# Gelu as tanh and polynomial on GpSimd, the MLP over three pairs of steps, values in runs of four

## The chip, the cores and the metric

The kernel runs on one core of one Trainium2 chip. The metric is device microseconds of one execution, the median of several runs. Engines: TensorE (PE; PEld is its weight load), VectorE (DVE), ScalarE (ACT), GpSimd (POOL), SyncE (SP, which issues the DMAs).

## The reference

A perceiver block over 16 batches of 64 rows of 256, in three residual parts. The first is cross attention to 1601 context rows per batch, with a temperature per head that a small MLP finds from the scores:

```
qk = einsum("bhqd,bhkd->bhqk", Q, K)            # 16 heads of 16
scores = qk / sqrt(16)
probs = softmax(scores)
feats = [mean(scores), mean(max(scores)), mean(var(probs))]     # per batch and head
hidden = gelu(feats @ w1.T + b1, approximate=False)             # 3 -> 64
hidden = gelu(hidden @ w2.T + b2, approximate=False)            # 64 -> 64
t = exp(clip(hidden @ w3.T + b3))                               # 64 -> 1
out = softmax(qk / (2 t)) @ V @ Wo.T + bo
```

The second part is a layer norm, a convolution of three taps, a gated linear recurrence along the rows and projections. The third is a feed forward net of width 704 whose inputs and weights are quantized to FP4 in blocks of 16. All is fp32.

## The kernel before

A slot is one batch: 32 steps, one for each unit of first scores (8 head pairs by 4 chunks of some 400 context rows). All engines walk the same steps in program order and meet at semaphores. TensorE works in pairs of steps: in an even step it does the scores of two units (`scores`, L704), two units of second products for the batch before (`scores2`, L725 and L735: 28 units, S2_AT says in which steps), and the products with the values of two units (`values`, L752); in most odd steps comes a projection of keys or values for the next batches (`project`, L658 for keys, L665 for values; PJ_PLAN). Step lists of a slot wrap: the second products of batch b start in step 14 of slot b and end in the first steps of slot b+1.

For a unit of first scores VectorE takes the maximum (`maxima`, negm), ScalarE the exponential (`exp1`, ering, three buffers), VectorE sums and squares (`sums`, est). TensorE's scores of unit u wait for the exponential of u-3. For a unit of second products ScalarE takes the exponential into a ring of NPR buffers (`exp2`, pring), which the values read.

When all units of a batch are through, in the next slot, VectorE makes its statistics in four parts (`statistics`, STATS_AT, lines 1406 to 1458): parts 0 and 1 end in fm, the features. Then comes the MLP: TensorE's three products (`temperature`, MLP_AT; L684, L687, L689, into tlp), ScalarE's Gelu behind the first two (`gelu`, L1024, with the bias), and VectorE's clip, ScalarE's exponential (L1123, C_AT) and VectorE's part 3, which scales the queries for the second products. ScalarE's Gelu needs another function table than its exponentials. Steps 38 and 39 of S2_AT are left free for it, and one exponential (S2_EARLY) is drawn ahead.

The rest of the block (tiles of two batches) hangs on the steps as a tail: `tail(s, pos)` with positions T_AT, 96 positions over three slots. The first slot of a tile's last third has s.last set: odd batches from 5 on. There the hidden rows are quantized in ten operations (`quantize`, L466 to L488): 0 to 3, 5 and 6 on VectorE (QUANT_AT), 4 and 7 to 9 on GpSimd (QUANT_POOL_AT), each waiting for the one before; positions 64, 65 and 68 are steps 0, 1 and 4 of such a slot.

GpSimd otherwise makes the low half of each context block (L1264, behind `split_context`, CTX_AT), sums keys (`key_sums`, L1250) and does pieces of the tail.

Of the kernel before, what the change touches and what calls it, by code (L numbers as in the profile page):

```python
# [12 lines left out]
P = 128  # L13
# [31 lines left out]
NPR = 5  # L45
# [13 lines left out]
def unit1(u):  # L59
# [7 lines left out]
PJ_PLAN = [(1, ("k", 4, 0)), (3, ("v", 4, 0)), (5, ("k", 5, 0)), (9, ("v", 5, 0)), (11, ("k", 6, 0)),  # L67
           (12, ("v", 6, 0)), (13, ("m",)), (17, ("k", 0, 1)), (19, ("v", 0, 1)), (21, ("k", 1, 1)), (23, ("v", 1, 1)),
# [10 lines left out]
S1_P = [0, 1, 2, 3, 4, 5, 6, 7, 2, 3, 0, 1, 4, 5, 6, 7] + 2 * list(range(NPAIR))  # L79
# [9 lines left out]
for _n, _w in [("bq", 2), ("bk", 2), ("bv", 2), ("b1", 1), ("b2", 1), ("b3", 1), ("ln_g", 2), ("ln_b", 2),  # L89
# [15 lines left out]
SETUP_HALVES = SETUP_KV + 4  # L105
# [164 lines left out]
def build(nc, t, q_dram, out):  # L270
    ctx = ExitStack()
    with ctx:
# [20 lines left out]
        w1m = sb("w1m", [P, 3, DH])  # L293
        fm = sb("fm", [P, 3, 2, NPAIR])
        w2s = sb("w2s", [DH, P])
        w3b = sb("w3b", [DH, P])
# [49 lines left out]
        hid = sb("hid", [DH, 2, H])  # L346
# [82 lines left out]
        mlp_full, mlp_free = sem("mlp_full"), sem("mlp_free")  # L429
        sc = sem("sc")  # L430
# [88 lines left out]
        def _(sp):  # L519
# [18 lines left out]
            for w, n in ((blockmask, "blockmask"), (w2s, "w2"), (w3b, "w3b")):  # L538
                sp.dma_start(w[:, :], t[n]).then_inc(consts_in, 16)
# [73 lines left out]
        def _(pe):  # L613
# [56 lines left out]
            def temperature(s, n):  # L670

                need(pe, mlp_free, s.lin(N_MLP, n - N_MLP))
                if n == 0:
                    need(pe, sc, s.lin(SC_N, SC_VAR - SC_N))
                    if s.last:
                        need(pe, td, s.last.td("up1"))
                    if s.tail and s.r == 2:
                        need(pe, ta, s.ta("g1"))
                    if s.has(3, 3):
                        pe.wait_ge(wt_out, WT_USES)  # L680
                    if s.b == 2:
# [301 lines left out]
        def _(act):  # L983
# [38 lines left out]
            def gelu(s, n):  # L1022
# [93 lines left out]
            def slot(s):  # L1116
                plan = {step: (use, what) for step, use, what in s.plan()}
                for step in range(STEPS):
                    if s.has(1, B) and step == GELU_AT + 1:
                        gelu(s, 1)  # L1120
# [4 lines left out]
                    if s_.has(1, B) and v < S2U and not s_.drains() and v != S2_EARLY:  # L1125
# [25 lines left out]
                    if step == GELU_AT and s.prev().has(1, B):  # L1151
                        exp2(s.prev(), S2_EARLY)
                    if s.has(1, B) and step == GELU_AT:
                        gelu(s, 0)
# [42 lines left out]
        def _(pool):  # L1197
            nc.gpsimd.memset(powh[:, :], -0.5)
            nc.gpsimd.memset(epst[:, :], EPS).then_inc(setup_pool, 1)
# [39 lines left out]

            def key_sums(s, use, what):  # L1240
# [36 lines left out]
            def last_tile(s):  # L1277
# [20 lines left out]
                tail(s.last, 68)  # L1298
# [8 lines left out]
        def _(dve):  # L1307
# [38 lines left out]
            c(nc.vector.tensor_scalar(halves[:, 4:6], cols[:, COL["bq"][0]:COL["bq"][0] + 2], 0.25, None, ALU.mult), False)  # L1346
            assert c.n == SETUP_HALVES
# [16 lines left out]
            for f, k in enumerate((1.0 / (SQ * SK), -1.0 / SQ, 1.0 / SQ)):  # L1364
                c(nc.vector.tensor_scalar(w1m[:, f, :], w1b[:, f, :], k, None, ALU.mult), False)
# [258 lines left out]
            def last_tile(s):  # L1624
# [63 lines left out]
                tail(s.last, 68, s)  # L1688
# [94 lines left out]
```

## Time and profile before

| what | value |
|---|---|
| runs | 1212.34, 1214.36, 1218.31 us, median 1214.36 |
| profiled execution: span, first to last instruction | 1213.1 us |
| TensorE busy | 1101.5 us (91%) |
| VectorE, ScalarE, GpSimd busy | 812.4 (67%), 765.5 (63%), 406.0 us (33%) |
| TensorE's mean granted clock | 0.897 of full |

The page gives no time for the profiled execution but its span, which lies among the runs' times. A busy TensorE counts a matmul from its start to its modelled end, so it can be busy at either clock.

### The profile page before, as it was taken

The numbers are of one execution on the slowest core, as the hardware profiler recorded it, in microseconds if no ns is written. First come the engines' busy times: TensorE is split into PE (matmuls) and PEld (weight loads), VectorE is DVE, ScalarE is ACT, GpSimd is POOL, SyncE is SP. The second block draws the span as 40 slices with busy tenths as digits, with TensorE's granted clock in tenths as the row PEclk, the third lists the DMA queues.
The fourth block names the chain that finished last, engine by engine and source line by source line (L and its number), as shares of the span: only waits on it lengthen the run. The fifth ranks groups of instructions, "written<-read, shape, count | busy, mean of one in ns | idle before, by whom it ended". The sixth has DMA issues, their size and how long they took to land.

```text
span 1213.1 us, 39205 instructions
## 1 busy us (share of the span) xinstructions
PE 1101.5 (91%) x14964; PEld 892.8 (74%) x14964; DVE 812.4 (67%) x2128; ACT 765.5 (63%) x1547; POOL 406.0 (33%) x420
## 2 busy tenths in 40 slices
PE   3867799999999999999999999999999999999864
PEld 3535587878888787878878797878787887867743
DVE  4467667566776776677777776577667777578245
ACT  2434576776766676767766776667767676766521
POOL 2268352223232331433232332333143233331223
PEclk9968798987979897989999898989889898989787
DMA  4610010201010111102010111102020100000000
GB/s 132 193 29 27 23 37 4 61 11 42 19 44 21 36 29 28 37 2 54 11 45 20 37 29 29 36 4 61 2 54 11 45 20 19 3 2 6 8 2 9
DMA packets 46812, 38.85 MB, mean 32 GB/s; under 512 B 14576, under 2 KB 46000, under 8 KB 46640
## 3 DMA queue, kind: packets, MB, share of 16 engines
q1 hardware_dynamic: 46640, 36.41, 11.1%
q8 instruction: 125, 2.05, 0.7%
q14 instruction: 47, 0.39, 0.1%
HBM read 34.30 MB, written 2.10 MB: 30 GB/s over the span
## 4 chain that ended last, share of the span: by engine, by line
PE 75%; DVE 12%; issue 5%; ACT 4%; DMA 2%; POOL 1%; SPq 1%; DVEq 0%; ACTq 0%; POOLq 0%
PE pjp L665 14%; PE s1p L704 14%; PE s2p L735 13%; PE pjp L658 12%; PE pvp L752 8%; DVE est L1392 3%; DVE negm L1386 2%; PE tlp L848 2%; PE tlp L866 1%; PE tlp L787 1%; ACT ering L1045 1%; PE tlp L842 1%; PE s2p L725 1%; PE s2p L645 1%; PE tlp L809 1%
## 5 line engine op out<-in xcount | busy, mean ns | idle before, releaser
L1386 DVE TENSOR_REDUCE negm<-s1p 128x1 f32<-128x400 f32 (+1 forms) x512 | 289.8, 566 | 199.1 <-PE s1p L704 196.6
L1045 ACT ACTIVATE ering<-s1p,negm 128x400 f32<-128x400 f32 (+1 forms) x512 | 303.8, 597 | 118.6 <-DVE negm L1386 112.2
L1056 ACT ACTIVATE pring<-s2p 128x512 f32<-128x512 f32 x427 | 240.8, 565 | 148.1 <-PE s2p L735 145.1
L704 PE MATMUL s1p<-kt,qbd 32*128 32x400 f32 (+1 forms) x1024 | 305.2, 608 | 28.1 <-ACT ering L1045 26.1
L1392 DVE BATCH_NORM_STATS2 est<-ering 128x6 f32<-128x400 f32 (+1 forms) x512 | 290.7, 568 | 19.6 <-ACT ering L1045 19.6
L735 PE MATMUL s2p<-q2bd,kt 32*128 32x128 f32 (+1 forms) x3192 | 244.6, 285 | 0.0
L735 PEld LDWEIGHTS s2p<-q2bd,kt 32*128 32x128 f32 (+1 forms) x3192 | 233.3, 194 | 5.8
L658 PE MATMUL pjp<-cr,wkv 128*128 128x256 f32 (+1 forms) x1344 | 192.4, 295 | 29.7 <-DVE vt L1358 19.2
L1264 POOL TENSOR_TENSOR cr<-stage,cr 128x512 fp32r<-128x512 f32 (+1 forms) x112 | 132.1, 1180 | 234.3 <-ACT cr L1036 234.3
L658 PEld LDWEIGHTS pjp<-cr,wkv 128*128 128x128 f32 x1344 | 171.8, 198 | 45.5 <-issue 29.1
L665 PE MATMUL pjp<-wkv,cr 128*128 128x256 f32 (+1 forms) x1200 | 195.7, 318 | 10.0 <-ACT kt L1018 9.8
L665 PEld LDWEIGHTS pjp<-wkv,cr 128*128 128x128 f32 (+1 forms) x1200 | 170.0, 210 | 36.2 <-ACT kt L1018 16.2
L704 PEld LDWEIGHTS s1p<-kt,qbd 32*128 32x128 f32 x1024 | 102.8, 203 | 90.4 <-ACT ering L1045 47.8
L1250 POOL TENSOR_TENSOR ksum<-ksum,kt 128x512 f32<-128x512 f32 (+1 forms) x80 | 82.8, 1034 | 177.6 <-ACT kt L1018 177.6
L752 PE MATMUL pvp<-pring,vt 128*32 128x64 f32 (+1 forms) x6512 | 140.1, 226 | 0.7 <-issue 0.7
L752 PEld LDWEIGHTS pvp<-pring,vt 128*32 128x32 f32 (+1 forms) x6512 | 103.9, 112 | 38.2 <-issue 16.3
L725 PE MATMUL s2p<-shrow,ones_r 32*128 32x512 f32 x430 | 127.1, 503 | 5.3 <-ACT pring L1056 4.6
L1018 ACT ACTIVATE kt<-pjp 128x512 f32<-128x512 f32 (+1 forms) x112 | 61.8, 552 | 30.0 <-PE pjp L658 27.3
L1005 ACT ACTIVATE vt<-pjp 128x512 f32<-128x512 f32 (+1 forms) x108 | 61.2, 567 | 28.1 <-PE pjp L665 24.2
L1385 DVE COPY feat<-s1p 128x2 f32<-128x2 f32 x128 | 19.6, 153 | 83.0 <-PE s1p L704 82.3
L1036 ACT ACTIVATE cr<-stage 128x512 fp32r<-128x512 f32 (+1 forms) x112 | 65.2, 582 | 9.9 <-DMA stage<-in_ctx 9.9
L725 PEld LDWEIGHTS s2p<-shrow,ones_r 32*128 32x128 f32 x430 | 49.7, 185 | 18.8 <-ACT pring L1056 13.4
(278 smaller groups left out, 1033.1 us busy)
## 6 DMA issues: line engine op xcount, KB each, us to landing
stage<-in_ctx SPq DMA_DIRECT2D x96, 256.0 KB, 3.0
qbd<-q_dram SPq DMA_DIRECT2D x128, 8.0 KB, 1.8
stage<-in_ctx SPq DMA_DIRECT2D x16, 65.0 KB, 2.5
vt<-in_x SPq DMA_DIRECT2D x1, 1024.0 KB, 6.8
q_dram<-late SPq DMA_DIRECT2D x1, 1024.0 KB, 4.6
late<-in_x SPq DMA_DIRECT2D x7, 128.0 KB, 2.3
out_y<-late SPq DMA_DIRECT2D x7, 128.0 KB, 1.8
late<-in_gate SPq DMA_DIRECT2D x1, 768.0 KB, 4.9
```

The lines of the kernel that those rows point to most:

```text
L658: mm = nc.tensor.matmul(bank[:, 2 * P * g:2 * P * g + n], wkv[:, 0, wp, d, P * g:P * g + P], c[:, cp, d, 0:n], start=(cp + wp + d == 0), s ...
L665: mm = nc.tensor.matmul(bank[0:m, D * j:D * j + D], c[:, cp, d, P * j:P * j + m], wkv[:, 1, wp, d, :], start=(cp + wp + d == 0), stop=((cp ...
L704: nc.tensor.matmul(s1p[u % 3][:, 0:w], qbd[s.par][rows, g, :], kt[s.par][rows, g, lo:lo + w], start=True, stop=True).then_inc(s1_full, 1)
L725: nc.tensor.matmul(s2_bank(s, v)[0:ms[0], 0:DB * P * n], ones_r[rows, 0:ms[0]], shrow[rows, :, :].unsqueeze(1).to_broadcast([RT, n, DB, P] ...
L735: mm = nc.tensor.matmul(s2_bank(s, v)[0:ms[i], at:at + P], kt[1 - s.par][rows, g, lo:lo + ms[i]], q2bd[1 - s.par][rows, g, :], start=False ...
L752: mm = nc.tensor.matmul(pvp[32 * q:32 * q + 32, SQ * r:SQ * r + SQ], vhead(1 - s.par, k + i, ms[i], g, r, j), ring_place(s, v)[0:ms[i], at ...
L1045: nc.scalar.activation(ering[:, u % 3, 0:w], s1p[u % 3][:, 0:w], ACT.Exp, bias=negm[s.par][:, p, c:c + 1]).then_inc(s1_exp, 1)
L1056: nc.scalar.activation(ring_place(s, v)[0:m, 0:n], s2_bank(s, v)[0:m, 0:n], ACT.Exp).then_inc(s2_exp, 1)
L1250: nc.gpsimd.tensor_tensor(ksum[:, :, 0:m], was, k[:, :, 2 * P * w:2 * P * w + m], ALU.add).then_inc(ks_part, 1)
L1264: nc.gpsimd.tensor_tensor(c[:, 1, :, 0:n], stage[:, w, :, 0:n], c[:, 0, :, 0:n].bitcast(F32), ALU.subtract).then_inc(ctx_lo, 1)
L1386: nc.vector.tensor_reduce(negm[s.par][:, p, ch:ch + 1], s1p[u % 3][:, 0:w], AX.X, ALU.max, negate=True).then_inc(s1_max, 1)
L1392: nc.vector.bn_stats(est[:, p, ch, :], ering[:, u % 3, 0:CH[ch][1]]).then_inc(s1_sum, 1)
```

## The change

- `gelu` leaves ScalarE. Of each of the two layers' products ScalarE writes x/2 with the bias (Identity) and the square of x (Square); GpSimd computes from the square, by a polynomial of degree 6 in two halves, what stands in the tanh, in ten instructions (part 0); ScalarE takes the tanh; GpSimd multiplies and adds (part 1, two instructions).
- Layers are 128 wide instead of 64, with zeros that GpSimd writes at the start.
- The three products go to steps 5, 7 and 9; the first stands ahead of step 5's projection, the others behind theirs. ScalarE's two activations come at the start of steps 6 and 8, its tanh at the start of 7 and 9, and GpSimd's two parts at the start of the same steps. Statistics parts 2 and 3 go to steps 9 and 11, the exponential of the temperature to 10.
- The two idle steps of the second products are gone; the projections ("v", 5), ("k", 6), ("v", 6) go to steps 7, 9 and 11, the split of context block 6 to step 4, the finish to steps 12 and 13.
- Values run for four units in every second pair of steps, with six ring buffers.
- Position 68 of the quantizing becomes 66 (Q_LAST): step 2 instead of 4.

```diff
-NPR = 5
+NPR = 6
+BURST = 4
-PJ_PLAN = [(1, ("k", 4, 0)), (3, ("v", 4, 0)), (5, ("k", 5, 0)), (9, ("v", 5, 0)), (11, ("k", 6, 0)),
-           (12, ("v", 6, 0)), (13, ("m",)), (17, ("k", 0, 1)), (19, ("v", 0, 1)), (21, ("k", 1, 1)), (23, ("v", 1, 1)),
+PJ_PLAN = [(1, ("k", 4, 0)), (3, ("v", 4, 0)), (5, ("k", 5, 0)), (7, ("v", 5, 0)), (9, ("k", 6, 0)),
+           (11, ("v", 6, 0)), (13, ("m",)), (17, ("k", 0, 1)), (19, ("v", 0, 1)), (21, ("k", 1, 1)), (23, ("v", 1, 1)),
-CTX_AT = {1: (5, 0), 9: (6, 0), 11: (0, 1), 15: (1, 1), 20: (2, 1), 24: (3, 1), 28: (4, 1)}
+CTX_AT = {1: (5, 0), 4: (6, 0), 11: (0, 1), 15: (1, 1), 20: (2, 1), 24: (3, 1), 28: (4, 1)}
-S2_IDLE = (38, 39)
-S2_AT = [s for s in range(14, 14 + S2U + 2) if s not in S2_IDLE]
-S2_EARLY = S2_AT.index(STEPS + 5)
-STATS_AT = [1, 3, 8, 10]
-MLP_AT = {5: 0, 6: 1, 7: 2}
+S2_AT = list(range(14, 14 + S2U))
+STATS_AT = [1, 3, 9, 11]
+MLP_AT = {5: 0, 7: 1, 9: 2}
-W_AT, GELU_AT, C_AT = 2, 5, 9
-FIN_AT = [14, 15]
+W_AT, C_AT = 2, 10
+GELU_AT = [6, 8]
+FIN_AT = [12, 13]
+Q_LAST = T_AT["up1"] + 4
-            T_AT["up1"] + 2: (1, range(0, 2)), T_AT["up1"] + 3: (1, range(2, 4)), 68: (1, range(5, 7))}
+            T_AT["up1"] + 2: (1, range(0, 2)), T_AT["up1"] + 3: (1, range(2, 4)), Q_LAST: (1, range(5, 7))}
-                 68: (1, range(7, 10))}
+                 Q_LAST: (1, range(7, 10))}
...
-                            values(s_, v)
-                            values(s_, v + 1)
+                        if s_.has(1, B) and v < S2U and not s_.drains() and (v + 2) % BURST == 0:
+                            for k in range(v + 2 - BURST, v + 2):
+                                values(s_, k)
...
+                    if MLP_AT.get(step) == 0 and s.has(1, B):
+                        temperature(s, 0)
                     if step in plan:
                         project(s, *plan[step])
-                    if step % 2 == 1 and step in MLP_AT and s.has(1, B):
+                    if MLP_AT.get(step, 0) > 0 and s.has(1, B):
                         temperature(s, MLP_AT[step])
...
+            def gelu_in(s, n):
                 need(act, mlp_full, s.lin(N_MLP, n + 1 - N_MLP))
-                nc.scalar.activation(hid[:, n, :], tlp[0:DH, 0:H], ACT.Gelu,
-                                     bias=col("b1" if n == 0 else "b2", 0, DH)).then_inc(mlp_free, 1)
+                nc.scalar.activation(gx[:, n, :], tlp[:, 0:H], ACT.Identity, bias=halves[:, 6 + n:7 + n],
+                                     scale=0.5).then_inc(ge_in, 1)
+                nc.scalar.activation(gs[:, 0, :], tlp[:, 0:H], ACT.Square,
+                                     bias=col("b1" if n == 0 else "b2")).then_inc(ge_in, 1)
+
+            def gelu_tanh(s, n):
+                need(act, ge, s.lin(2 * GE_N, GE_N * n + GE_N - 1 - 2 * GE_N))
+                nc.scalar.activation(gy[:, n, :], gy[:, n, :], ACT.Tanh).then_inc(ge_th, 1)
...
+            def gelu(s, n, part):
+
+                base = s.lin(2 * GE_N, GE_N * n - 2 * GE_N)
+                x, sq, y = gx[:, n, :], gs[:, 0, :], gy[:, n, :]
+
+                def step_(k, ins):
+                    ins.then_inc(ge, 1)
+                    pool.wait_ge(ge, base + k + 1)
+
+                def wide(v, k):
+                    return v.unsqueeze(1).to_broadcast([P, k, H])
+
+                if part == 0:
+                    need(pool, ge_in, s.lin(4, 2 * n + 2 - 4))
+                    step_(0, nc.gpsimd.tensor_tensor(gs[:, 1, :], sq, sq, ALU.mult))
+                    step_(1, nc.gpsimd.tensor_tensor(ga[:, :, :], wide(sq, RQ), erf_r[:, 1, :, :], ALU.mult))
+                    step_(2, nc.gpsimd.tensor_tensor(ga[:, :, :], ga[:, :, :], erf_r[:, 0, :, :], ALU.add))
+                    for k in range(RQ - 1):
+                        top = ga[:, RQ - 1, :] if k == 0 else gb[:, :]
+                        step_(3 + 2 * k, nc.gpsimd.tensor_tensor(gb[:, :], top, gs[:, 1, :], ALU.mult))
+                        step_(4 + 2 * k, nc.gpsimd.tensor_tensor(gb[:, :], gb[:, :], ga[:, RQ - 2 - k, :], ALU.add))
+                    step_(9, nc.gpsimd.tensor_tensor(y, gb[:, :], x, ALU.mult))
+                else:
+                    need(pool, ge_th, s.lin(2, n + 1 - 2))
+                    step_(10, nc.gpsimd.tensor_tensor(y, y, x, ALU.mult))
+                    nc.gpsimd.tensor_tensor(hid[:, n, :], y, x, ALU.add).then_inc(mlp_free, 1)
```

H is 16 and RQ is 4 (the polynomial's coefficients in two rows of four).

## Rows read from the trace of the kernel before

**Rows 1.** The page: its first line, and the chain that ended last.
```profile
span 1213.1 us, 39205 instructions
...
PE 75%; DVE 12%; issue 5%; ACT 4%; DMA 2%; POOL 1%; SPq 1%; DVEq 0%; ACTq 0%; POOLq 0%
```
**Rows 2.** Two stretches: length; PE, PEld, DVE, ACT, POOL busy; granted clock; DMA.
```profile
564.00:587.00 23.00, 23.00 (x410) 20.51 (x409) 16.65 (x50) 16.94 (x37) 9.07 (x11) 1.00 0.15 37
594.00:617.00 23.00, 21.64 (x239) 16.74 (x232) 13.63 (x36) 14.57 (x31) 4.72 (x6) 0.78 0.05 11
```
**Rows 3.** TensorE's timeline, slot of batch 8: start, duration, line; in brackets the idle before.
```profile
593.52 0.60 PE L704 MATMUL s1p<-kt,qbd 32*128 32x400 f32 x2
...
601.01 2.00 PE L704 MATMUL s1p<-kt,qbd 32*128 32x400 f32 x3 [1.36 <-ACT ering L1045]
...
603.61 2.93 PE L665 MATMUL pjp<-wkv,cr 128*128 128x256 f32 x12
606.47 1.04 PE L704 MATMUL s1p<-kt,qbd 32*128 32x400 f32 x2
...
609.18 1.53 PE L658 MATMUL pjp<-cr,wkv 128*128 128x66 f32 x12
...
614.26 1.03 PE L704 MATMUL s1p<-kt,qbd 32*128 32x400 f32 x2
```
**Rows 4.** TensorE's timeline, values in batch 8's slot and in the drain.
```profile
594.86 0.65 PE L752 MATMUL pvp<-pring,vt 128*32 128x64 f32 x32
595.44 1.65 PE L658 MATMUL pjp<-cr,wkv 128*128 128x256 f32 x12
...
1143.48 1.10 PE L752 MATMUL pvp<-pring,vt 128*32 128x64 f32 x64
1144.51 0.51 PE L725 MATMUL s1p<-shrow,ones_r 32*128 32x512 f32 x3
```
**Rows 5.** ScalarE's groups by line: count, busy, mean ns of one, idle before.
```profile
L1024 ACT ACT_TABLE_LOAD x16 | 20.5, 1283 | 0.3
...
L1024 ACT ACTIVATE hid<-tlp,cols 64x16 f32<-64x16 f32 x32 | 8.6, 270 | 10.1 <-PE tlp L687 9.9
```
**Rows 6.** TensorE's timeline, slot of batch 9.
```profile
660.85 0.74 PE L704 MATMUL s1p<-kt,qbd 32*128 32x400 f32 x2
...
665.35 0.49 PE L684 MATMUL tlp<-fm,w1m 128*64 128x16 f32 x6 [0.33 <-DVE fm L1432]
```
**Rows 7.** GpSimd's groups by line, two narrow ones with two tensors in.
```profile
L1212 POOL TENSOR_TENSOR attnt<-fin,bvp 128x128 f32<-128x128 f32 x16 | 6.4, 398 | 1.3
...
L1202 POOL TENSOR_TENSOR rstd<-mv,epst 128x8 f32<-128x8 f32 x1 | 0.2, 203 | 15.0 <-DVE mv L1352 15.0
```
**Rows 8.** GpSimd's timeline, slot of batch 9.
```profile
659.83 1.40 POOL L475 TENSOR_TENSOR qa<-late,qs 128x704 f32<-128x704 f32 x1 [8.20 <-DVE qs L473]
661.18 1.28 POOL L1264 TENSOR_TENSOR cr<-stage,cr 128x512 fp32r<-128x512 f32 x1
662.40 1.20 POOL L1250 TENSOR_TENSOR ksum<-ksum,kt 128x512 f32<-128x512 f32 x1
...
668.88 1.67 POOL L486 TENSOR_TENSOR qa<-qa,qm 128x704 f32<-128x704 f32 x1
670.62 1.39 POOL L488 TENSOR_TENSOR late<-qa,qs 128x704 f32<-128x704 f32 x1
```
**Rows 9.** VectorE's timeline, slot of batch 9.
```profile
661.59 0.92 DVE L1421 TENSOR_TENSOR st<-st 128x32 f32<-128x32 f32 x1
662.54 1.20 DVE L1423 TENSOR_TENSOR es<-es,st 128x128 f32<-128x128 f32 x1
...
664.74 0.36 DVE L1432 TENSOR_SCALAR fm<-r,cst 128x8 f32<-128x8 f32 x2
...
665.98 0.51 DVE L479 TENSOR_SCALAR qm<-qa 128x704 int32<-128x704 int32 x1
```
**Rows 10.** One line of VectorE: durations in ns, least, median, most.
```profile
L1409 DVE TENSOR_TENSOR feat<-feat x16: 158/160/1262, 118.2 to 1118.7; 128x8 f32<-128x8 f32 x16
```

More of the change, by code:

```diff
@@ L104 @@
 SETUP_KV = 6 * DB
-SETUP_HALVES = SETUP_KV + 4
+SETUP_HALVES = SETUP_KV + 5
 SETUP_MV = SETUP_LN = SETUP_HALVES + 2 * TILES
@@ L292, in build @@
         wkv = sb("wkv", [P, 2, 2, DB, D], F32R)
-        w1m = sb("w1m", [P, 3, DH])
+        w1m = sb("w1m", [P, 3, P])
         fm = sb("fm", [P, 3, 2, NPAIR])
-        w2s = sb("w2s", [DH, P])
-        w3b = sb("w3b", [DH, P])
+        w2s = sb("w2s", [P, P])
+        w3b = sb("w3b", [P, P])
+        erf_r = sb("erf_r", [P, 2, RQ, H])
         wi, wg2, wout = (sb(n, [P, DB, D]) for n in ("wi", "wg2", "wout"))
@@ L345, in build @@
         hm = sb("hm", [P, DB, H])
-        hid = sb("hid", [DH, 2, H])
+        hid = sb("hid", [P, 2, H])
+        gx = sb("gx", [P, 2, H])
+        gs = sb("gs", [P, 2, H])
+        ga = sb("ga", [P, RQ, H])
+        gb = sb("gb", [P, H])
+        gy = sb("gy", [P, 2, H])
         lt = sb("lt", [P, 3, H])
@@ L537, in _ @@
                 load_context(w, slice(0, 1))
-            for w, n in ((blockmask, "blockmask"), (w2s, "w2"), (w3b, "w3b")):
+            for w, n in ((blockmask[:, :], "blockmask"), (w2s[0:DH, :], "w2"), (w3b[0:DH, :], "w3b")):
                 sp.dma_start(w[:, :], t[n]).then_inc(consts_in, 16)
@@ L682, in temperature @@
                         pe.wait_ge(wt_out, len(W_SLOT[1]))
+                    if s.b == 1:
+                        pe.wait_ge(w_zero, 3)
                     for f in range(3):
-                        mm = nc.tensor.matmul(tlp[0:DH, 0:H], w1m[:, f, :], fm[:, f, :, :].rearrange("p i h -> p (i h)"),
+                        mm = nc.tensor.matmul(tlp[:, 0:H], w1m[:, f, :], fm[:, f, :, :].rearrange("p i h -> p (i h)"),
                                               start=(f == 0), stop=(f == 2))
@@ L1118, in slot @@
                 for step in range(STEPS):
-                    if s.has(1, B) and step == GELU_AT + 1:
-                        gelu(s, 1)
+                    if s.has(1, B) and step in GELU_AT:
+                        gelu_in(s, GELU_AT.index(step))
+                    if s.has(1, B) and step - 1 in GELU_AT:
+                        gelu_tanh(s, GELU_AT.index(step - 1))
                     if s.has(1, B) and step == C_AT:
@@ L1124, in slot @@
                     s_, v = s.second(step, 1)
-                    if s_.has(1, B) and v < S2U and not s_.drains() and v != S2_EARLY:
+                    if s_.has(1, B) and v < S2U and not s_.drains():
                         exp2(s_, v)
@@ L1150, in slot @@
                         tail(s, step + STEPS * (s.r - 1), s)
[L1151 to L1154, printed above, removed]
             def last_tile(s):
@@ L1198, in _ @@
             nc.gpsimd.memset(powh[:, :], -0.5)
+            nc.gpsimd.memset(w1m[:, :, DH:P], 0.0).then_inc(w_zero, 1)
+            pool.wait_ge(w_zero, 1)
+            nc.gpsimd.memset(w2s[DH:P, :], 0.0).then_inc(w_zero, 1)
+            pool.wait_ge(w_zero, 2)
+            nc.gpsimd.memset(w3b[DH:P, :], 0.0).then_inc(w_zero, 1)
+            pool.wait_ge(w_zero, 3)
+            for k in range(2 * RQ):
+                nc.gpsimd.memset(erf_r[:, k % 2, k // 2, :], 2.0 * (ERF_R + [0.0])[k])
             nc.gpsimd.memset(epst[:, :], EPS).then_inc(setup_pool, 1)
@@ L1254, in slot @@
                 for step in range(STEPS):
+                    if s.has(1, B) and step in GELU_AT:
+                        gelu(s, GELU_AT.index(step), 0)
+                    if s.has(1, B) and step - 1 in GELU_AT:
+                        gelu(s, GELU_AT.index(step - 1), 1)
                     s_, at = s.unit(step, 2)
@@ L1297, in last_tile @@
                 rstd_of(2)
-                tail(s.last, 68)
+                tail(s.last, Q_LAST)
                 h_ = blocks16(l_hb[:, 0:FC])
@@ L1687, in last_tile @@
                                                      op1=ALU.subtract), False)
-                tail(s.last, 68, s)
+                tail(s.last, Q_LAST, s)
                 dve.wait_ge(lp, LP["out"])
```

15 lines of the change are left out of this document (9 added, 6 removed).

## The prediction

> **What bounds the kernel now.** I read the page first: the chain of waits is three quarters TensorE [rows 1]. So what counts is where TensorE loses time. The stretches show it: in 23 us between two MLPs it is busy throughout at full clock (PEclk 1.00, 2.4 GHz), in 23 us around an MLP it is idle for 1.36 us and the mean clock is 0.78, that is, 44% of the stretch at the half level (1.2 GHz), which takes 5 us of work from it [rows 2]. Every batch has one MLP, so this comes sixteen times. TensorE's timeline in the slot of batch 8 shows the order: scores of steps 8 and 9 wait 1.36 us for an exponential, and what follows runs at half clock, one projection taking 2.93 us where it takes 1.65 before [rows 3, 4]. The exponential is late because ScalarE loads the Gelu table, does two activations of 0.27 us and loads the old table back, 1.28 us each way, sixteen times [rows 5].
>
> I call P the start of TensorE's pair of steps 4 and 5. In this slot P is 593.52, steps 8, 10 and 14 start at P+7.5, P+12.95 and P+20.74 [rows 3].
>
> **One layer by GpSimd.** The two table loads go, and between a product and the next stands: the product, 0.4 us (the first, of three matmuls, takes 0.49 [rows 6]); two activations, 0.45 with their overlap, and later a tanh, 0.27 [rows 5]; ten GpSimd instructions, each waiting for the one before, and two more. No row has a 16-wide one. The nearest are 128x8 at 0.203 and 128x128 at 0.398 us [rows 7]; I take 0.22 for the ten 16-wide and 0.30 for the two 64-wide, because 16 is nearest to 8. A dependent GpSimd instruction starts 0.07 us after the one before it ended [rows 8]. So 2.4 + 0.8 before the tanh and 0.55 behind it, and with signals 4.9 us in all. Bounds: all twelve at 0.203 give 4.4, all at 0.398 give 6.8.
>
> **An ordinary slot** (batches 1 to 4, 6, 8, 10, 12, 14: nine). The first product moves ahead of the projection of step 5 and there are no values in that pair: it starts at P+1.34, where values started [rows 3, 4]. Then TensorE has 0.3 for it, the projection 1.6, scores and second products about 1.3, a run of 64 values instructions 1.03 with 0.15 of change, the projection of step 7 1.6: the second product at P+7.3. Its input is there at P+1.34+4.9 = P+6.2, 0.7 later if ScalarE is busy: no wait. The third product can't start before P+7.3+4.9 = P+12.2, and all TensorE has meanwhile is scores, the last second products (together 1.3) and the short projection of step 9, 1.53 [rows 3]: an idle stretch of about 2 us, not less than today's 1.36. So I expect the clock to fall as it does now, only later. Steps 10 start at P+12.5 instead of P+12.95. From there to steps 14 it took 7.8 us; of that the short projection (1.5) and a pair of second products (0.7) are now ahead, so 5.6, and up to 0.8 more because more of it is at half clock. Steps 14 at P+18.1 to P+18.9 instead of P+20.74: 1.9 to 2.7 us gained, of which I take 2.0. Bounds: nothing, if the half-clock stretch grows by as much, and 4, if it doesn't come. Nine slots: -18 (0 to -36).
>
> **The six slots with a tile's tail in their first steps** (batches 5, 7, ... 15, which have s.last; that of batch 9 is shown). Here the hidden rows' quantizing moves from step 4 to step 2, ahead of the second part of the statistics. What the trace shows of such neighbours: two statistics instructions with two tensor inputs, 0.17 and 0.29 us otherwise, took 0.92 and 1.20, each ending just as a GpSimd instruction ended [rows 8, 9]; a 128x8 one ranges from 0.16 to 1.26 [rows 10]. VectorE's such instructions wait out the GpSimd instruction in progress. Now line them up. GpSimd's operation 4 ends at 661.2, its split at 662.5 [rows 8]. VectorE's operations 5 and 6, half a microsecond each [rows 9], must wait for operation 4 and, as they go SBUF to SBUF, probably for the split: done at 663.4. Behind them in VectorE's order are a maximum and a sum (1.0), so the statistics start at 664.4, not 661.59. At 663.5 GpSimd starts operations 7 to 9, 1.67, 1.67 and 1.39 us back to back, then key sums: busy to 669. The statistics take 1.85 us free of holds (3.5 from 661.59 to the end at 665.1, less 1.66 of holds); four of them have two inputs. At the least two are held, the first till 665.2, the third till 667.0: done at 667.6. If each is, 670. I take 668.3.
>
> TensorE is at the first product at about 662.5 (660.85 + 1.34, and some wait for an exponential) [rows 6] and stands there over 5 us, with the projection and all scores queued behind it; so the clock has fallen when the projection starts: 2.9 us. Steps 6 start at 668.3 + 0.3 + 2.9 = 671.5. Now the product starts at 665.35 with the projection already done, steps 6 at 665.8 [rows 6]: 5.7 late. From steps 6 to 10 both orders take about 9 us (1.3 + 1.2 + 1.6 + 4.9 + 0.3 = 9.3 new), and behind, what is saved is lost to a clock that is up there today. So +5.5 each. Bounds: statistics at 667.6 and the projection at full clock, +3; at 670 and half clock longer, +8. Six slots: +33 (18 to 48).
>
> By the Trainium skill (Advanced Engine Details and Errata, GPSIMD Details), GpSimd shares a read and a write interface with VectorE and conflicts with instructions that have two SBUF inputs or run in a two-port mode. The rows agree for two inputs; for the last statistics pair, which has one, no row shows a hold. If its two-port clause takes them in, the statistics end 1.4 us later and the sum is 8 higher. The sum here leaves that out.
>
> **Values in runs of four.** From the first of 32 values instructions to what follows: 0.58 us; of 64, in the drain: 1.03 [rows 4]. Joining two saves 0.13. Seven joins in each of 15 slots: 13.7 us. Not all of it lies where TensorE sets the pace, and each late run holds back a tail product: I take -8 (-3 to -14). The sixth ring buffer and two idle steps gone cost nothing: exponentials of a run's successors find free places. The second products' end and the finish come two steps earlier, the last context block's split five; with it SyncE issues that block's next load sooner. Nothing waits for these, and no DMA is added.
>
> **The rest.** In the last slot no projections hide the two passages of 4.9 us: +2 (0 to 4). GpSimd's memsets at the start lie in its wait of 15.0 us [rows 7].
>
> Sum: -18 + 33 - 8 + 2 = +9. The profiled execution's own time is its span, 1213.1 [rows 1]; the runs' median is 1.3 above. So 1223.
>
> **Rivals.** *The statistics slip through* (faster). If VectorE isn't held in step 3, it ends at 664.4 + 1.85 = 666.2 and the six slots lose 2.5 each: -18 + 15 - 8 + 2 = -9, so 1205. It decides at the point where the first product of batch 9's slot starts less than 1 us after the free chain would allow. For it: at some borders between GpSimd instructions VectorE does get in. Against: two of two were held in six slots. *Held, but at the kind bounds* (same): holds at the least, projection at full clock: +4 each, 24 - 18 - 8 + 2 = 0, so 1214. *GpSimd dear* (slower still): 0.4 us an instruction, a passage of 6.8; the second product waits about 1 us and the third 1.9 longer, 16 times 2.9: 1270. Against: 128x8 at 0.203. *Square not in the loaded table*: four loads a slot in place of two, 82 us of ScalarE, on the path for most of it: above 1270. Tanh and exponentials follow each other today without loads; Square isn't in the trace.
>
> **How the numbers follow.** Forecast 0.50, slips through 0.19, kind bounds 0.20, dear 0.08, table 0.03. A difference of 0.5% (6 us) is about what this measurement tells from none. Slower: 0.47 of the forecast's half, the dear and the table: 0.58. Faster: the first rival and a little: 0.20. Same: 0.22. The forecast's own range is 1210 to 1238; for 8 in 10 it must reach the first rival's and the bounds of the six slots: 1200 to 1246.
>
> **What would show it.** After: no table load but the first; GpSimd's 16-wide instructions at 0.2 to 0.25; in batch 9's slot statistics of line "st" with durations near 1 and TensorE idle for some 5 us before the first product; in batch 8's slot an idle stretch before the third product and PEclk at 0.5 behind it, though shorter. I'm wrong if that wait in the six slots is under 2 us, if the clock stays up in the ordinary ones, or if GpSimd's passage is well off 4.9.

## The result, and the profile after

The changed kernel takes 1334.07 us (median of 4, 1333.12 to 1336.77), beside 1214.34 for the kernel before on the same chip: ratio 1.095, interval 1.090 to 1.100. Slower, as forecast, but by 120 us where 9 were forecast, and far outside the range. The profiled execution has a span of 1332.2 us, 119.1 more than that of [rows 1]. One run of those below, of fill_wait, fell in the chip's slower state and is left out.

The page of the changed kernel: its first line, the busy time of each engine, and the chain.
```profile
span 1332.2 us, 39925 instructions
...
PE 1166.6 (88%) x14964; PEld 938.9 (70%) x14964; DVE 840.9 (63%) x2129; ACT 733.2 (55%) x1579; POOL 498.0 (37%) x815
...
PE 59%; issue 14%; POOL 11%; DVE 10%; ACT 3%; DMA 1%; POOLq 1%; SPq 1%; ACTq 0%; DVEq 0%
```
Read TensorE's busy time first. The kernel before has 1101.5 us for the same 14964 matmuls. So 65 of the 119 us are the same matmuls taking longer, and 54 are idle time (span less busy time: 111.6 before, 165.6 after). The mean granted clock fell from 0.897 to 0.829; as it has two levels, the time at the half one is 2 x (1 - 0.897) x 1213 = 250 us before and 2 x (1 - 0.829) x 1332 = 456 us after. The reader should keep this pair, busy and clock, for every run below.

Groups by line of the changed kernel, idle time before the group and its releaser at the end: the first and third product, the polynomial's instructions, and ScalarE's only table load.
```profile
L703 PE MATMUL tlp<-fm,w1m 128*128 128x16 f32 x96 | 17.6, 312 | 46.4 <-DVE fm L1495 37.5 <-issue 8.9
L708 PE MATMUL tlp<-hid,w3b 128*128 128x16 f32 x32 | 9.1, 363 | 22.1 <-POOL hid L1296 22.1
L1291 POOL TENSOR_TENSOR gb<-gb,ga 128x16 f32<-128x16 f32 x96 | 21.2, 221 | 7.5
L1286 POOL TENSOR_TENSOR ga<-gs,erf_r 128x64 f32<-128x64 f32 x32 | 10.3, 320 | 2.5
L1061 ACT ACT_TABLE_LOAD x1 | 1.3, 1283 | 0.7 <-PEq L1789 0.7
```
Now the two slots that the prediction worked out. Stretches of both kernels, from step 0 of batch 8's slot to that of batch 9's, and on to batch 10's (columns as in [rows 2]), first the kernel before, with the part of batch 8's slot in which its clock is low:
```profile
584.12:653.62 69.50, 67.96 (x935) 55.02 (x935) 46.68 (x128) 47.33 (x96) 20.78 (x24) 0.93 0.11 29
601.50:615.20 13.70, 13.70 (x108) 10.37 (x108) 8.01 (x23) 7.83 (x19) 4.72 (x6) 0.63 0.03 8
...
653.62:718.15 64.53, 61.66 (x930) 51.66 (x929) 48.70 (x125) 46.53 (x96) 24.53 (x25) 0.95 0.11 30
```
and the changed one, where three more rows cut batch 8's slot where the clock falls, at the start of the wait before the third product, and where it comes back:
```profile
621.35:695.43 74.08, 70.98 (x936) 57.73 (x935) 46.80 (x128) 45.23 (x98) 26.57 (x48) 0.84 0.11 27
695.43:771.59 76.16, 65.57 (x929) 54.82 (x928) 53.16 (x125) 44.84 (x98) 29.97 (x49) 0.87 0.10 26
...
621.35:641.70 20.35, 19.84 (x307) 17.46 (x306) 14.53 (x43) 13.63 (x34) 9.12 (x26) 1.00 0.01 2
641.70:665.60 23.90, 21.93 (x132) 15.79 (x134) 15.24 (x43) 10.96 (x24) 7.20 (x13) 0.50 0.18 45
665.60:695.43 29.83, 29.21 (x503) 24.48 (x499) 17.04 (x42) 20.64 (x40) 10.25 (x10) 1.00 0.11 30
```
Batch 8's slot is 4.6 us longer, and two thirds of that is busy time (3.0) at a lower clock: 23.9 us without a break at half clock. Batch 9's is 11.6 longer, 7.7 of it idle. Taken over all slots, from the first score of one step 0 to that of the next on TensorE's timeline: the nine ordinary ones are 34 us longer together (3.8 each), those of batches 5, 7, 9, 11 and 13 60 us (12 each), and what begins with batch 15's, the drain in it, 29 us; batch 0's is 4 shorter. The time at half clock, worked out as above for each slot, grew from 137 to 212 us in the nine, from 41 to 123 in the five and from 42 to 93 in the last.

TensorE's timeline of the changed kernel, batch 8's slot, where P is 630.78:
```profile
632.12 0.84 PE L703 MATMUL tlp<-fm,w1m 128*128 128x16 f32 x6
...
637.82 0.29 PE L706 MATMUL tlp<-hid,w2s 128*128 128x16 f32 x2
...
642.76 0.61 PE L708 MATMUL tlp<-hid,w3b 128*128 128x16 f32 x2 [1.29 <-POOL hid L1296]
643.30 1.70 PE L723 MATMUL s1p<-kt,qbd 32*128 32x400 f32 x4
...
651.36 1.90 PE L723 MATMUL s1p<-kt,qbd 32*128 32x400 f32 x4
654.17 0.79 PE L744 MATMUL s2p<-shrow,ones_r 32*128 32x512 f32 x2 [0.91 <-ACT shrow L1031]
...
656.60 2.08 PE L848 MATMUL tlp<-wout,late 128*128 128x256 f32 x4
658.60 1.04 PE L723 MATMUL s1p<-kt,qbd 32*128 32x400 f32 x2
```
The products stand at P+1.34, P+7.04 and P+11.98, and steps 10 at P+12.52. Steps 14 stand at P+20.58, steps 16 at P+27.82: steps 14 and 15 take 7.24 us, with the tail's product of line 848 at 2.08. The same product and steps 16 in the kernel before, where steps 14 start at 614.26 [rows 3]:
```profile
616.27 1.13 PE L829 MATMUL tlp<-wout,late 128*128 128x256 f32 x4
617.33 0.78 PE L704 MATMUL s1p<-kt,qbd 32*128 32x400 f32 x2
```

The same in batch 9's slot (P is 703.11), then VectorE's statistics there, and GpSimd beside them:
```profile
712.11 1.43 PE L703 MATMUL tlp<-fm,w1m 128*128 128x16 f32 x6 [7.44 <-DVE fm L1495]
713.38 2.91 PE L675 MATMUL pjp<-cr,wkv 128*128 128x256 f32 x12
716.22 0.89 PE L723 MATMUL s1p<-kt,qbd 32*128 32x400 f32 x2
```
```profile
706.08 0.92 DVE L1484 TENSOR_TENSOR st<-st 128x32 f32<-128x32 f32 x1
707.03 1.81 DVE L1486 TENSOR_TENSOR es<-es,st 128x128 f32<-128x128 f32 x1
...
710.21 1.09 DVE L1492 SCALAR_TENSOR_TENSOR r<-r 128x8 f32<-128x8 f32 x1
711.34 0.52 DVE L1495 TENSOR_SCALAR fm<-r,cst 128x8 f32<-128x8 f32 x2
```
```profile
705.28 1.67 POOL L501 TENSOR_TENSOR qa<-qa,qm 128x704 f32<-128x704 f32 x1 [1.02 <-DVE qm L499]
707.02 1.67 POOL L503 TENSOR_TENSOR qa<-qa,qm 128x704 f32<-128x704 f32 x1
708.77 1.38 POOL L505 TENSOR_TENSOR late<-qa,qs 128x704 f32<-128x704 f32 x1
710.11 1.17 POOL L1308 TENSOR_TENSOR ksum<-ksum,kt 128x512 f32<-128x512 f32 x1
```
The 1.81 us instruction takes 0.291 at least; each of the first three ends within 0.15 us of a GpSimd instruction's end. The quantizing does stand in the statistics' way, and TensorE waits 7.44 us. In the five other such slots the holds fall otherwise: there the last two statistics, which have one input and write fm, are held. VectorE's timeline in batch 7's slot, then GpSimd's:
```profile
559.05 2.38 DVE L1495 TENSOR_SCALAR fm<-r,cst 128x8 f32<-128x8 f32 x2
```
```profile
558.87 1.39 POOL L505 TENSOR_TENSOR late<-qa,qs 128x704 f32<-128x704 f32 x1
560.23 1.17 POOL L1308 TENSOR_TENSOR ksum<-ksum,kt 128x512 f32<-128x512 f32 x1
```
The pair took 0.36 us in [rows 9]; here it takes 2.38 and ends 0.03 us after the second GpSimd instruction.

### The profile page after: what moved, and what is told of

It is laid out like the page before. It is cut to its first block, busy times and chain, and to the rows that moved or that the text cites. A ratio compares the mean times of both kernels' runs of the same rounds, so it can differ in the third digit from the quotient of the medians.

```text
span 1332.2 us, 39925 instructions
## 1 busy us (share of the span) xinstructions
PE 1166.6 (88%) x14964; PEld 938.9 (70%) x14964; DVE 840.9 (63%) x2129; ACT 733.2 (55%) x1579; POOL 498.0 (37%) x815
## 4 chain that ended last, share of the span: by engine, by line
PE 59%; issue 14%; POOL 11%; DVE 10%; ACT 3%; DMA 1%; POOLq 1%; SPq 1%; ACTq 0%; DVEq 0%
PE s1p L723 11%; PE s2p L754 11%; PE pjp L682 9%; PE pjp L675 8%; PE pvp L771 7%; DVE est L1455 2%; PE tlp L885 2%; POOL ksum L1308 2%; DVE negm L1449 2%; PE s2p L744 2%; POOL gb L1290 1%; POOL gb L1291 1%; PE tlp L848 1%; PE tlp L861 1%; POOL cr L1326 1%
## 5 line engine op out<-in xcount | busy, mean ns | idle before, releaser
L1081 ACT ACTIVATE pring<-s2p 128x512 f32<-128x512 f32 (+1 forms) x428 | 242.0, 566 | 157.4 <-PE s2p L754 154.2
L754 PE MATMUL s2p<-q2bd,kt 32*128 32x128 f32 (+1 forms) x3192 | 259.7, 295 | 0.0
L754 PEld LDWEIGHTS s2p<-q2bd,kt 32*128 32x128 f32 (+1 forms) x3192 | 250.9, 205 | 5.8
L675 PE MATMUL pjp<-cr,wkv 128*128 128x256 f32 (+1 forms) x1344 | 208.5, 311 | 32.6 <-DVE vt L1421 18.6
L675 PEld LDWEIGHTS pjp<-cr,wkv 128*128 128x128 f32 x1344 | 187.1, 214 | 49.9 <-issue 29.0
L682 PE MATMUL pjp<-wkv,cr 128*128 128x256 f32 (+1 forms) x1200 | 181.0, 301 | 4.9 <-ACT kt L1037 4.9
L682 PEld LDWEIGHTS pjp<-wkv,cr 128*128 128x128 f32 (+1 forms) x1200 | 155.6, 192 | 23.2 <-ACT kt L1037 11.7
L744 PE MATMUL s2p<-shrow,ones_r 32*128 32x512 f32 x430 | 138.2, 523 | 16.6 <-ACT shrow L1031 12.9
L771 PE MATMUL pvp<-pring,vt 128*32 128x64 f32 (+1 forms) x6560 | 125.8, 232 | 0.8 <-issue 0.6
L744 PEld LDWEIGHTS s2p<-shrow,ones_r 32*128 32x128 f32 x430 | 55.8, 191 | 52.3 <-ACT shrow L1031 29.6
```

Of the source, the lines that this page charges most:

```text
L675: mm = nc.tensor.matmul(bank[:, 2 * P * g:2 * P * g + n], wkv[:, 0, wp, d, P * g:P * g + P], c[:, cp, d, 0:n], start=(cp + wp + d == 0), s ...
L682: mm = nc.tensor.matmul(bank[0:m, D * j:D * j + D], c[:, cp, d, P * j:P * j + m], wkv[:, 1, wp, d, :], start=(cp + wp + d == 0), stop=((cp ...
L744: nc.tensor.matmul(s2_bank(s, v)[0:ms[0], 0:DB * P * n], ones_r[rows, 0:ms[0]], shrow[rows, :, :].unsqueeze(1).to_broadcast([RT, n, DB, P] ...
L754: mm = nc.tensor.matmul(s2_bank(s, v)[0:ms[i], at:at + P], kt[1 - s.par][rows, g, lo:lo + ms[i]], q2bd[1 - s.par][rows, g, :], start=False ...
L771: mm = nc.tensor.matmul(pvp[32 * q:32 * q + 32, SQ * r:SQ * r + SQ], vhead(1 - s.par, k + i, ms[i], g, r, j), ring_place(s, v)[0:ms[i], at ...
L1081: nc.scalar.activation(ring_place(s, v)[0:m, 0:n], s2_bank(s, v)[0:m, 0:n], ACT.Exp).then_inc(s2_exp, 1)
```

## The experiments

Eighteen runs, all timed beside the kernel before; "us" is the median. Spans, busy times and clocks are of the profiled executions. The kernel before took 1217.2 to 1219.2 us beside these runs and 1214.3 beside the changed kernel, so a difference of a few us between two runs is not read.

**Undoing parts of the change.**

q68, the quantizing back at step 4:
```diff
-Q_LAST = T_AT["up1"] + 4
+Q_LAST = T_AT["up1"] + 6
```


> The changed kernel with the hidden rows' quantizing back at step 4 (position 68). Theory A, the statistics of the six slots are late because they stand behind the quantizing: TensorE's 7.4 us of idle before the first product go in these slots, the 10 us of half clock behind it too, and the time falls by about 6 x 8 = 48 us, to 1285; the nine other slots keep theirs. Rival B, it is GpSimd's key sums and context splits, or the new passage, that hold VectorE: the wait stays above 4 us and the time within 10 us of 1334.

1331.8 us: no gain. A is right about the wait and wrong about the time. TensorE's and GpSimd's timelines of q68 in batch 9's slot:
```profile
706.21 1.43 PE L703 MATMUL tlp<-fm,w1m 128*128 128x16 f32 x6 [2.47 <-DVE fm L1495]
717.30 0.40 PE L706 MATMUL tlp<-hid,w2s 128*128 128x16 f32 x2 [2.66 <-POOL hid L1296]
```
```profile
711.53 1.39 POOL L505 TENSOR_TENSOR late<-qa,qs 128x704 f32<-128x704 f32 x1
712.88 0.47 POOL L1326 TENSOR_TENSOR cr<-stage,cr 128x132 fp32r<-128x132 f32 x1
713.30 0.21 POOL L1285 TENSOR_TENSOR gs<-gs 128x16 f32<-128x16 f32 x1
```
The wait of 7.4 fell to 2.5, but now the passage stands behind the quantizing and the second product waits 2.7. In the five slots idle time falls by 16 us together and the time by 1: the rest went into busy time. The mean clock stayed at 0.826.

short, the polynomial cut to two terms (GE_N = 4):
```diff
+step_(0, nc.gpsimd.tensor_tensor(gb[:, :], sq, erf_r[:, 1, 0, :], ALU.mult))
+step_(1, nc.gpsimd.tensor_tensor(gb[:, :], gb[:, :], erf_r[:, 0, 0, :], ALU.add))
+step_(2, nc.gpsimd.tensor_tensor(y, gb[:, :], x, ALU.mult))
...
```


> The changed kernel with the polynomial cut to its first two terms, three GpSimd instructions ahead of the tanh in place of ten (the output differs slightly), so that a passage takes about 2.6 us in place of 4.9. Theory C, the idle 1.2 to 1.3 us before the third product bring TensorE to half clock for 20 to 24 us: without that wait the ordinary slots stay at full clock, gain 7 to 10 us each, the six others and the last some 5, and the time falls by 90 to 120 us, to about 1230. Rival D, the new plan is thin in steps 10 to 16, and the clock falls there whatever the product does: only the waits go, 16 x 1.3 = 21 us, to about 1312.

1298.9 us, nearer to D than to C. The third product waits nowhere above 0.2 us any more, and yet, in batch 8's slot, the clock falls there. Stretches of short in that slot:
```profile
608.57:628.60 20.03, 19.75 (x308) 17.48 (x307) 14.54 (x43) 14.56 (x37) 6.30 (x14) 1.00 0.01 2
628.60:645.70 17.10, 16.19 (x96) 10.59 (x97) 11.89 (x34) 7.30 (x16) 5.29 (x8) 0.50 0.18 48
```
Before 628.6 the timeline has no idle stretch above 0.3 us, but a projection of 66 columns and products of 16. So no wait is needed for the clock to fall.

short_q68, both of these:

> Both of these edits. A and C: no slot waits for a product, 1175 to 1190, below the kernel before. A and D: about 1265. B and C: about 1225. If quantizing at step 4 comes into the passage's way (GpSimd runs 4.7 us of it), the six slots wait for the second product instead and the time stays above 1195.

1262.1 us, what A and D gave: with a short passage the quantizing at step 4 no longer delays it, and batch 9's slot falls from 76.6 to 70.0 us.

pairs (BURST = 2):

> The changed kernel with values' products in runs of two (BURST = 2). The prediction's term, 0.13 us for each join: 8 to 14 us slower, 1342 to 1348. Theory E, a join is worth less, for most of it lies beside other engines' work: 0 to 4 us slower. Rival F, the long runs leave TensorE thin in the steps between and cost it clock, in the last slots above all (29 us longer than before): faster, 1310 to 1325.

1321.6 us, 12 below the changed kernel: F's direction, the opposite of the prediction's term.

**The moved projections.** plan is short_q68 with
```diff
...
-(7, ("v", 5, 0)), (9, ("k", 6, 0)), (11, ("v", 6, 0))
+(9, ("v", 5, 0)), (11, ("k", 6, 0)), (12, ("v", 6, 0))
...
```


> short_q68 (1262 us) with the three projections back at steps 9, 11 and 12. Theory D, the moved projections leave steps 10 to 15 thin, and that is where the clock falls even without a wait (half clock from 20 to 37 us after the start of the slots of batches 6, 8, 10, 12, 14 in short_q68, with no idle stretch ahead of it): with them back the half-clock stretch shrinks from 17 us to 10 or less, the sum of half clock from 350 us to about 250, and the time falls by 35 to 50 us, to 1212 to 1227. Rival H, the clock follows the waits alone (that of the first product and the 0.8 us at step 15): the half clock stays as long, and the time at 1255 to 1268; the second product, with no projection at step 7 to hide its passage, may wait 0.5 us more.

1245.3 us, 17 less: D's direction at half its size. Batch 8's slot of plan, with the 10.2 us of half clock in the row below (17.1 in short), is 66.1 us long, 3.4 shorter than before the change; the six others don't follow (71.0 in batch 9's), for without a projection at step 7 their second product waits 1.5 to 1.8, behind the quantizing.
```profile
612.40:622.60 10.20, 10.20 (x55) 7.40 (x53) 8.11 (x21) 4.41 (x9) 5.32 (x8) 0.51 0.32 78
```
plan_pairs (plan, BURST = 2):

> The run plan, with values' products in runs of two. Theory F (long runs leave TensorE thin in the steps between; taking them back gave 12 us in the changed kernel): 8 to 15 us below plan. Rival, the 12 us came from the interplay with the long passage: within 3 us of plan. The prediction's term: 8 us above plan.

1263.7 us: 18 above plan, so F falls. What runs of four are worth has no fixed sign; it went with the clock both times (0.829 to 0.839 in pairs, 0.868 to 0.852 here).

plan_pairs_behind, in which every product follows the step's projection:

> The run plan_pairs, with the first product behind the projection of step 5, as in the kernel before. Theory I, the six slots' first product waits 2.5 us because it is asked for 1.6 us too early: the wait falls below 1 us, the half clock behind it goes, 10 to 25 us below plan_pairs. Rival G, the second product then has only scores to hide a passage of 2.6 us, waits about 1 us in all sixteen slots, and the clock falls in each: 20 to 80 us above plan_pairs.

1294.8 us, 31 above, as G had it, but not by G's wait: the ordinary slots' second product waits only 0.3 to 0.4 us from batch 2 on. Yet the nine are 33 us longer together than in plan_pairs, with 2 us more of idle time and the half clock up from 116 to 184 us; the five others are 6 shorter. In the six the first product's wait fell to 0.3, as I has it, but the second now waits 5.2 to 5.8, for its passage stands behind GpSimd's 4.7 us of quantizing with less in between to cover it.

long_plan_pairs_behind, the same with ten instructions:

> The run plan_pairs_behind, with the whole polynomial (ten instructions ahead of the tanh, a passage of 4.9 us). If the passage is what must be hidden: second and third product wait some 2 to 3 us each in every slot and the time is 60 to 100 us above plan_pairs_behind. If the order of the work around it decides alone: within 15 us.

1335.2 us, 40 more, between both: the second product waits 2.2 to 2.3 in the ordinary slots (3.7 in batch 1's) and 7.4 to 7.9 in the six.

lateq, the changed kernel with the quantizing at step 10, behind the third product, and the tail's next parts moved back:
```diff
-"h_t0": 75, "h_t1": 77, "down": 78}
+"h_t0": 79, "h_t1": 81, "down": 82}
...
-Q_LAST = T_AT["up1"] + 4
+Q_LAST = T_AT["up1"] + 12
```


> The changed kernel with the last third of the hidden rows' quantizing behind the MLP (position 74, step 10) and the tail's next three parts moved from 75, 77, 78 to 79, 81, 82. Theory A, the six slots' statistics stand behind that quantizing: the 7.0 to 7.4 us of idle before the first product go, the passage is not in anybody's way as it was in q68, and with the 10 us of half clock the time falls by about 50 us, to 1284. Rival J, the clock takes it back: the six slots become like the other ones (74 us with 24 us of half clock), 3 us less each, about 1315. Rival B, other GpSimd work holds the statistics: idle above 4 us, time within 10 us of 1334.

1349.4 us, slower still; none of the three times came. The first product's wait fell to 2.5, which shows A's mechanism a second time. But the quantizing now holds VectorE's next instructions: in batch 9's slot the blocks of the second queries (least 0.417 us) take
```profile
735.55 1.59 DVE L1521 SCALAR_TENSOR_TENSOR q2bd<-qbd,ccol 128x256 f32<-128x256 f32 x1
```
and the transposes behind them wait 3.27 us. The mean clock is 0.815.

short_plan_lateq, plan with this placing:

> The run plan (1245 us) with this late quantizing in place of that at step 4. A and D together: in the six slots neither the first product (2.5 us in plan) nor the second (1.5 to 1.8) waits, these slots come to the 66 us of the others, and the time falls by about 30 us, to 1205 to 1217, at or below the kernel before. B: waits and time stay as in plan, 1240 to 1250.

1274.6 us, 29 above plan: the second product waits no more, the first still does (2.5), and before the transposes stands a wait of 2.9 in two of these slots and of 0.6 in three.

**One part alone in the kernel before.** before_v5:
```diff
...
-(9, ("v", 5, 0)), (11, ("k", 6, 0))
+(7, ("v", 5, 0)), (11, ("k", 6, 0))
...
```


> The kernel before with one full projection moved from step 9 to step 7, nothing else. Theory D, the clock stays low where work is thin: the half-clock stretch behind the MLP grows (17 us in all in the slot of batch 8 is 10.2 in the kernel before), the sum of half clock from 252 us to above 290, and the time rises by 8 to 30 us. Rival K, the order of the same work costs nothing: within 5 us.

1311.6 us against 1218.8: 1.076 (1.071 to 1.080), far more than D foresaw, from one projection moved by two steps. TensorE's timeline in batch 8's slot:
```profile
635.94 2.93 PE L665 MATMUL pjp<-wkv,cr 128*128 128x256 f32 x12 [2.17 <-ACT kt L1018]
...
643.56 1.03 PE L704 MATMUL s1p<-kt,qbd 32*128 32x400 f32 x1 [1.55 <-ACT ering L1045]
```
There it meets ScalarE's table loads: the bank it needs is read out only behind the second of them. ScalarE's timeline there:
```profile
633.51 1.28 ACT L1045 ACT_TABLE_LOAD   x1
634.80 0.59 ACT L1045 ACTIVATE ering<-s1p,negm 128x400 f32<-128x400 f32 x1
635.30 0.59 ACT L1018 ACTIVATE kt<-pjp 128x512 f32<-128x512 f32 x1
```
Idle time grows by 33 us and busy time, for the same matmuls, by 64 (1101.5 to 1165.7); the clock falls to 0.837. As the waits and the thin steps behind came together, this run doesn't part them.

before_runs, the kernel before with runs of four and NPR = 6:

> The kernel before with values' products in runs of four and the sixth ring buffer, nothing else. The prediction's term: 3 to 14 us faster. Theory F as plan_pairs left it, the sign hangs on where the clock falls: between 10 us slower and 10 us faster, with the sum of half clock moving the same way as the time. If runs cost by themselves: 5 to 20 us slower at an unchanged sum of half clock.

1222.8 us, ratio 1.004 (0.998 to 1.010), clock 0.895: no difference.

long_plan, the changed kernel with the three projections back alone:

> The changed kernel with the three projections back at steps 9, 11 and 12, all else as changed. Theory D, the moved projections carry the loss: half clock from 457 us to below 380 and the time down by 20 to 60 us. Rival N, the projection of step 7 is what hides the second passage: the second product waits some 2 us in all slots, the clock falls there, and the time is the same or up to 30 us above 1334.

1304.9 us, 29 below the changed kernel, half clock 2 x (1 - 0.861) x 1291 = 359 us. D, though the second product then waits 1.4 us in the ordinary slots from batch 4 on (N's wait came in part, its time didn't).

**Giving TensorE work in its waits.** The runs with fill in their names put matmuls of no use where TensorE waits; before_fill, at the head of step 8 of the kernel before:
```diff
+def fill(n):
+    for _ in range(n):
+        nc.tensor.matmul(pvp[:, D:2 * D], wkv[:, 0, 0, 0, 0:P], wkv[:, 1, 0, 0, :], start=False, ...)
...
+if step == 8 and s.has(2, B):
+    fill(10)
```


> The kernel before with ten matmuls of no use (about 0.12 us each at full clock, into unused columns of a bank) at the head of step 8, where TensorE waits 1.36 us. Theory L, that wait is what brings the clock down: the half clock behind it goes (252 us in all falls below 150), and with more work the kernel is 40 to 75 us faster, 1140 to 1175. Rival M, the clock falls there for the thin steps 8 to 12: no gain, 1210 to 1230, half clock as before.

1213.9 us against 1219.2, ratio 0.995 (0.991 to 0.999), far from L's 40 to 75 us. L's direction in the ordinary slots from batch 3 on (1 to 3 us shorter each), not in the six, most of which became 1 to 2 us longer.

before_fill_even, the same with "and not s.last":

> before_fill with the ten matmuls only in the slots without a tile's tail in their first steps. Theory L: slots of batches 4, 6, 8, 10, 12 and 14 at 66.5 us in place of 69.5 to 69.9, the six others at 64.2 to 65.4 as in the kernel before: 14 to 22 us below the kernel before, about 1200. Rival: a slot that ends sooner only shifts where the clock falls next, and the time is within 5 us of before_fill (1214).

1197.3 us against 1218.4, ratio 0.984 (0.981 to 0.987): faster than both kernels, with 90 matmuls more in the trace (15054). Batch 8's slot of it, to be read beside its 69.50 us and 0.93 in the kernel before:
```profile
573.13:638.57 65.44, 65.29 (x945) 53.21 (x945) 46.66 (x128) 46.90 (x96) 20.83 (x24) 1.00 0.11 30
```
Ten more matmuls, 2.7 us less busy time, full clock throughout, 4.1 us gained. (Batch 4's slot was not helped: 70.1 us.)

fill_wait, ten of them ahead of the third product of the changed kernel:

> The changed kernel with the same ten matmuls ahead of the third product, where TensorE waits 1.2 to 1.4 us. Theory L: the 20 to 24 us of half clock in the ordinary slots shrink below 10, 1255 to 1295. Theory D as the run short bears it out (there the wait was gone and 17 us of half clock stayed): half clock 15 to 24 us a slot, 1320 to 1340.

1335.6 us (three runs, 1327.7 to 1340.9): as D had it. fill_thin adds twelve at the head of step 10:

> fill_wait with twelve more such matmuls at the head of step 10, where the new plan is thin. If thin work keeps the clock down, filling it up lifts it: 20 to 60 us below fill_wait. If not, the work is added on top, 1.5 us at full and 3 us at half clock in 15 slots: 20 to 45 us above fill_wait.

1347.7 us, 12 more, neither outcome in full: the clock did rise (0.842 to 0.858), by less than the added work costs.

plan_fill, plan with fill(20) in the six slots' first wait and fill(12) ahead of their second product:

> The run plan (1245 us) with twenty such matmuls in the wait of the first product and twelve ahead of the second, in the six slots with a tile's tail alone, where TensorE waits 2.5 and 1.5 us and 17 us of half clock follow. Theory L: those slots come near the 66 us of the others, and the time falls by 15 to 30 us, to 1215 to 1230. Rival: the clock stays down and the added work costs: 1245 to 1265.

1252.9 us, with runs from 1243.4 to 1260.0 where plan has 1244.7 to 1245.9: no gain, as the rival had it. The added matmuls delayed the passage, and the second product waits 3.1.

**By kind of slot.** How much longer than in the kernel before the slots are, in us, by the starts of steps 0 (the nine ordinary slots; those of batches 5 to 13; from batch 15's on):

| run | nine | five | last |
|---|---|---|---|
| changed | 34 | 60 | 29 |
| q68 | 35 | 59 | 26 |
| short | 7 | 59 | 23 |
| short_q68 | 6 | 29 | 12 |
| long_plan | 17 | 43 | 25 |
| plan | -18 | 36 | 18 |
| pairs | 26 | 65 | 19 |
| before_runs | -3 | -1 | 11 |
| before_v5 | 48 | 36 | 14 |
| before_fill_even | -25 | -3 | 7 |

## Why the prediction was wrong

**One layer by GpSimd: right.** 16-wide instructions take 0.22 us (predicted 0.22), 64-wide ones 0.32 (0.30); from the second product to the third it is 637.82 to 642.76, 4.94 us (4.9). The table loads are gone but for the first.

**An ordinary slot: right to steps 10, wrong behind.** The products came where they were put (P+1.34, 7.3 and 12.2 predicted), so did the wait before the third (about 2 predicted, 1.29 measured) and steps 10 (P+12.5). The step that failed is the next: "From there to steps 14 it took 7.8 us; ... so 5.6, and up to 0.8 more". It took 8.06, and steps 14 and 15, not in the sum at all, 7.24 where the kernel before took 3.07 (614.26 to 617.33). The prediction let the half clock move later and took its length from before. It grew from 10.1 us (13.7 at a mean of 0.63) to 23.9, and covered wide work that used to run at full clock. The worst bound, "nothing", assumed a stretch that grows by as much as is gained; nine slots cost 34 us instead of giving 18.

Two parts of the change carry this, as the table shows. With the passage short, alone, the nine slots are 7 us longer than before the change instead of 34; with the projections back, alone, 17; with both (plan, whose quantizing hardly touches these slots, see q68) 18 shorter. The long passage brings the wait before the third product. The moved projections bring thin work: a full projection left step 9, and what stands in steps 9 to 13 is narrow (a projection of 66 columns, one of 65 rows, values of 65 rows). The fall of the clock needs no wait: in short it comes without one, and in the changed kernel's batch 8 it comes when the third product's wait, which starts at 641.47, has lasted about 0.3 us. plan and long_plan show that taking the projections back gives 17 and 29 us in all; before_fill_even, that added work, and nothing else, raises the clock to 1.00 for a whole slot of the kernel before. By the Trainium skill (TensorE: Matmul & The Clock Gate, Part 1: The HAM clock gate), a low clock is the default and activity of the array releases it; the runs agree, with 65.44 us at 1.00 against 69.50 at 0.93. How much work of which kind is enough at a given place stays open: fill_wait and fill_thin didn't lift the clock for good.

**The six slots: the mechanism right, two sizes off.** The wait was forecast at over 5 us and is 6.9 to 7.4: in batch 9's slot the first product starts at P+9.0, where P+7.5 was taken and the far bound was P+9.2, since there all four statistics of two inputs were held. "Behind, what is saved is lost to a clock that is up there today" balanced the rest at zero; it cost 4.8 us more between steps 10 and 16 (steps 10 were 6.6 late against the kernel before, steps 16 11.4). So 12 each, not 5.5. And q68 and lateq show that cutting the wait alone gives nothing, for GpSimd's 4.7 us of quantizing delay something at each of the three places tried (steps 2, 4 and 10). With the quantizing at step 4 and the passage short as well, 31 of the five slots' 60 us go (short_q68); why 29 are left is open, beyond the first product's wait of 2.5 and a half clock of 79 us where 41 stood before. That VectorE's instructions wait for GpSimd's is what the Trainium skill, at the place that the prediction cited, says of two SBUF inputs (Advanced Engine Details and Errata, GPSIMD Details); 1.81 us for 0.291 agree. Its two-port clause, which the prediction named and left out of the sum, would fit what the five other slots show of one-input instructions: the pair that writes fm took 2.4 us in each, where 0.36 is in [rows 9], 2 us against the 1.4 that the prediction gave for it. In batch 9's slot the pair took 0.52.

**The last slots: too small.** From batch 15's step 0 on it took 29 us more, where 5.5 and 2 were forecast. 12 would be that slot's as one of its kind. For the rest the runs of four are one part: alone in the kernel before they lengthen this stretch by 11 us (before_runs), and without them the changed kernel's is 10 shorter (pairs); but plan_pairs is 4 longer there than plan. What is left stays open.

**Runs of four: no gain.** -8 was forecast; in the kernel before they gave nothing (1.004, 0.998 to 1.010), for the last stretch lost what the other slots gained and more, and elsewhere 12 us one way and 18 the other.

The rivals erred alike: each priced waits or table loads, none the longer half clock with which 65 of the 119 us came as busy time.

## What to carry to other kernels

When work is moved past a place where the clock falls, price the half clock for everything that will stand behind that place, and don't take its length from before; split a change of span into idle and busy time of the same matmuls first. Moving wide work out of a thin stretch can cost more than the wait that it was to hide. In a kernel bound by TensorE whose clock falls behind a short wait, try matmuls of no use in the wait, only in those slots where the trace shows that nothing else is delayed: here that was the only version faster than the kernel before by more than 1%.

## What was not expected of the hardware

- The clock fell to half without an idle stretch above 0.3 us ahead of it (short, batch 8's slot), with TensorE busy 16.2 of the next 17.1 us.
- Two VectorE instructions with one input, 0.36 us as a pair, took 2.38 beside GpSimd (batch 7's slot of the changed kernel).
- Ten useless matmuls a slot made the kernel 1.6% faster (before_fill_even).
- One projection moved by two steps cost 7.6% (before_v5), two thirds of it the same matmuls at a lower clock.
